# Mixture of experts in one-level Strassen form: raw weight slices of later experts requested at the step where their staging place comes free

## What was changed

Before, SyncE called for raw slice k one step ahead of the unit in which VectorE forms its sums, behind `load_whole` and `store_x` of the same step. After, it calls for slice k in the step after the unit in which VectorE takes the low parts of slice k-2 (the last reader of that staging place), ahead of `load_whole` and `store_x`; slices 8 and 9, the first two, are called for in steps 7 and 8. Within a step the load also stands ahead of the stores of the split parts and of `load_x`. Nothing else differs: the waits in `load_raw`, the units of the sums and splits and all arithmetic are the same. For slice 15 that moves the call from step 26 to step 25; for slice 16, the first of the next expert, from step 39 to step 27.

```diff
             for what, n in zip(("sum", "hi", "lo"), prep_units(k)):
                 prepared[what, n] = k
+
+
+        raw_loads = {}
+        for k in range(NF, NE * NF):
+            n = NF - 1 + k - NF if k < NF + 2 else prep_units(k - 2)[2] + 1
+            raw_loads.setdefault(n, []).append(k)
 
         @block.sync
         def _(sp):
@@ -277,12 +283,12 @@
                 if n == 2:
                     for j in range(2 * (NP - 2)):
                         sp.dma_start(x_copy[j // 2, j % 2], x_dram[j + 4]).then_inc(tokens_copied, 16)
+                for k in raw_loads.get(n, ()):
+                    load_raw(k)
                 if 1 <= g < NP - 1 and f == 0:
                     load_whole(g + 1)
                 if 1 <= g < NP and f == 2:
                     store_x(g)
-                if ("sum", n + 1) in prepared:
-                    load_raw(prepared["sum", n + 1])
                 if ("hi", n - 1) in prepared:
                     store_split_hi(prepared["hi", n - 1])
                 if ("lo", n - 1) in prepared:
```

## What the kernel has to compute

```python
def ref(hidden_states, gating_probs, shared_gate_prob, Wg, Wu, Wd, Sg, Su, Sd):
    h = hidden_states                                  # (64, 64, 256) f32
    g = jnp.einsum('bsd,edf->ebsf', h, Wg)             # 8 experts, D = 256, F = 1024
    u = jnp.einsum('bsd,edf->ebsf', h, Wu)
    expert_outs = jnp.einsum('ebsf,efd->ebsd', jax.nn.silu(g) * u, Wd)
    expert_output = jnp.einsum('be,ebsd->bsd', gating_probs, expert_outs)
    shared = jnp.einsum('bsf,fd->bsd', jax.nn.silu(h @ Sg) * (h @ Su), Sd)
    sg = shared_gate_prob[:, :, None]
    return (1.0 - sg) * expert_output + sg * shared

x = x + ref(x, ...)
```

## Baseline

| | |
|---|---|
| device time, median of 3 runs | 2188.96 us (2188.58 to 2190.08) |
| time of the profiled execution | 2189.35 us |
| its span in the profile | 2187.5 us |
| granted TensorE clock, mean | 0.998 |
| busy: TensorE, VectorE, ScalarE | 2168.6 us (99%), 1451.0 us (66%), 1185.9 us (54%) |
| DMA, share of 16 engines by the main queue | 47.5%, mean 180 GB/s |

### Profiler output for the unedited kernel

The page is one execution under the profiler, slowest core; times in us unless marked ns, Lnnn a source line. Parts: engine busy times, 40 slices in busy tenths (PEclk is TensorE's granted clock), DMA queues, the critical chain, the costliest instruction groups (busy, mean ns, idle before and its releaser), DMA issues.

```text
span 2187.5 us, 27766 instructions
## 1 busy us (share of the span) xinstructions
PE 2168.6 (99%) x9528; PEld 1789.6 (82%) x9528; DVE 1451.0 (66%) x2373; ACT 1185.9 (54%) x2190; POOL 0.2 (0%) x4
## 2 busy tenths in 40 slices
PE   9999899999999999999999999999999999999999
PEld 6888788888888888888888888888888888888887
DVE  8877466676677656766666667665776666765557
ACT  6656455555555555554555555555555455555554
POOL 0000000000000000000000000000000000000000
PEclk9999999999999999999999999999999999999999
DMA  5444743475344733483446634483257435572200
GB/s 215 172 177 176 278 172 140 182 248 216 153 174 163 292 131 122 167 297 157 171 180 219 258 120 170 167 296 151 108 192 275 178 153 192 184 283 91 100 30 39
DMA packets 65789, 393.21 MB, mean 180 GB/s; under 512 B 7472, under 2 KB 7472, under 8 KB 52784
## 3 DMA queue, kind: packets, MB, share of 16 engines
q1 hardware_dynamic: 65504, 390.92, 47.5%
q10 hardware_dynamic: 144, 0.52, 0.1%
HBM read 263.49 MB, written 130.02 MB: 180 GB/s over the span
## 4 chain that ended last, share of the span: by engine, by line
PE 96%; DMA 1%; DVE 1%; ACT 1%; issue 0%; SPq 0%; DVEq 0%; ACTq 0%
PE gu_ps L322 21%; PE gu_ps L324 20%; PE gu_ps L323 20%; PE down_ps L331 12%; PE down_ps L333 12%; PE down_ps L332 12%; DMA stage<-w 1%; ACT xop L431 0%; DVE w_lo L502 0%; ACT h L495 0%; ACT gu_ps L461 0%; DVE stage L502 0%; DVE h_lo L502 0%; DVE u L578 0%; DVE h L620 0%
## 5 line engine op out<-in xcount | busy, mean ns | idle before, releaser
L322 PE MATMUL gu_ps<-xop,w_hi 128*128 128x512 f32 x2016 | 786.7, 390 | 12.5 <-DVE u L606 8.6
L324 PE MATMUL gu_ps<-xop,w_hi 128*128 128x512 f32 x2016 | 784.9, 389 | 0.0
L323 PE MATMUL gu_ps<-xop,w_lo 128*128 128x512 f32 x2016 | 784.8, 389 | 0.0
L606 DVE TENSOR_TENSOR u<-p_sb,gu_ps 128x512 f32<-128x512 f32 x288 | 198.1, 688 | 647.5 <-PE gu_ps L324 646.9
L495 ACT ACTIVATE h<-gu_ps 128x512 f32<-128x512 f32 x288 | 172.3, 598 | 549.0 <-PE gu_ps L324 549.0
L322 PEld LDWEIGHTS gu_ps<-xop,w_hi 128*128 128x128 f32 x2016 | 378.8, 188 | 97.6 <-DVE u L606 9.2
L331 PE MATMUL down_ps<-h_hi,w_hi 128*128 128x512 f32 x1152 | 448.6, 389 | 1.4 <-DVE work L589 0.7
L333 PE MATMUL down_ps<-h_lo,w_hi 128*128 128x512 f32 x1152 | 448.5, 389 | 0.0
L332 PE MATMUL down_ps<-h_hi,w_lo 128*128 128x512 f32 x1152 | 448.4, 389 | 0.0
L324 PEld LDWEIGHTS gu_ps<-xop,w_hi 128*128 128x128 f32 x2016 | 378.8, 188 | 78.9
L323 PEld LDWEIGHTS gu_ps<-xop,w_lo 128*128 128x128 f32 x2016 | 379.0, 188 | 77.7
(11 more groups left out here) (34 smaller groups left out, 526.0 us busy)
## 6 DMA issues: line engine op xcount, KB each, us to landing
xop<-x_scratch SPq DMA_DIRECT2D x32, 3584.0 KB, 13.5
w_scratch<-split SPq DMA_DIRECT2D x128, 576.0 KB, 3.1
w_hi<-w_scratch SPq DMA_DIRECT2D x64, 576.0 KB, 5.2
w_lo<-w_scratch SPq DMA_DIRECT2D x64, 576.0 KB, 7.0
acc_scratch<-out_acc SPq DMA_DIRECT2D x32, 1024.0 KB, 4.9
out_acc<-acc_scratch SPq DMA_DIRECT2D x32, 1024.0 KB
stage<-w SPq DMA_DIRECT2D x72, 384.0 KB, 5.4
x_scratch<-xop SPq DMA_DIRECT2D x4, 3584.0 KB, 13.2
```

Source lines behind the costliest of these rows:

```text
L322: nc.tensor.matmul(out, w_hi[:, s, c], xop[:, x, b, 0], start=first, stop=False, skip_group_check=True)
L323: nc.tensor.matmul(out, w_lo[:, s, c], xop[:, x, b, 0], start=False, stop=False, skip_group_check=True)
L324: return nc.tensor.matmul(out, w_hi[:, s, c], xop[:, x, b, 1], start=False, stop=True, skip_group_check=True)
L606: nc.vector.tensor_tensor(u2[:, n % 2], p7_sb[:], gu_ps[:, BY, :], ALU.add).then_inc(u2_done, 1)
```

## On the chip

About level: a run takes 0.41% less time than it did.

| | before | after |
|---|---|---|
| device time, median of 6 | 2188.77 us (2187.78 to 2190.08) | 2179.58 us (2179.41 to 2179.86, and one of 2405.19) |
| time of the profiled execution | 2189.35 us | 2179.86 us |
| its span | 2187.5 us | 2178.1 us |
| granted TensorE clock, mean | 0.998 | 1.0 |

The ratio is 0.9959 with a 95% interval of 0.9947 to 0.9970: faster by 9.2 us, 0.4%. One of the six executions after ran in a slower state, at a mean granted clock of 0.851, and took 2405.19 us; the interval is of the others. (Six more lines of source stand ahead of the engines' programs, so L606 before is L612 after, L203 is L209, L238 is L244, L247 is L253, L242 is L248 and L231 is L237.)

What follows compares the result with a forecast made beforehand. The prediction took TensorE to bound the kernel. From 2188.96 us it took 10.0 for the hole and added 0.3 for ScalarE's wait: 2179.3 us, between 2177.5 and 2181.8, faster with chance 0.93.

Steps and rivals of the forecast that it cites:

- The bound: TensorE bounds the kernel, busy without a gap from 700 to 1400 us; its largest hole is 7.7 us at 220 us.
- The queue: SyncE's queue: slice 15 landed after 23.1 us behind two 3584 KB transfers; called one step earlier, it lands near 207.
- The price of the hole: Hole at 220 us: two units between adds of u took 25.0 us instead of 14.96, so 10.0 us are lost.
- What is given back: ScalarE may wait 1.5 us for `split` until the high-part store lands at 228.3 us; 0.3 us put on TensorE.
- The other 63 loads: Other loads move too, but all other waits on them in later experts sum to 0.8 us; none reached TensorE.
- The other side: Queue serves the high-part store or slot weights late, ScalarE stalls, a like hole costs all: 2189.5 us; same 0.05, slower 0.02.

## Review

### Why the prediction was right, and where a size was off

**The bound.** The prediction said that TensorE bounds the kernel and that of its few holes the one of 7.7 us, at 220 us, was the one to win. It was right. The main cause of the measured gain of 9.2 us (2188.77 to 2179.58) is that raw slice 15, 384 KB of weights that VectorE needs at 218 us, no longer waits in the DMA queue behind the 3584 KB store of x: with that one load moved and the 63 others in their old places the kernel took 2179.25 us, and with the 63 moved and that one put back 2188.75 us, against 2188.86 us for the kernel before beside them.

**The queue.** The prediction said that slice 15 landed late because two transfers of 3584 KB stood ahead of it. That was right as to the order, but getting ahead of one of the two was worth the whole gain: called for between them, slice 15 landed 15.6 us after its issue, VectorE waited 0.6 us, TensorE not at all, and the kernel took 2179.36 us. Behind both it landed after 23.1 us and VectorE waited 9.0. After the change it landed after 3.1 us, near 205; the prediction had 207. The Trainium skill, page "DMA: Bandwidth & Descriptors", section "Queues, rings and completion order", says that each DMA engine takes the descriptors of a ring in ring order; with the load between the two transfers landing at 218.7 us, behind the one ahead (217.8) and ahead of the one behind (227.3), the trace agrees. The same section warns that this is no promise of completion in order.

**The price of the hole.** The prediction took 10.0 us from the distance of two of VectorE's adds of u, which come once in each unit of work, not the 7.7 us of idle time, and put the rest down to the clock. That step held for the profiled execution: the add came 10.05 us earlier after the change, and the clock row of the stretch reads 1.0 where it had read 0.61. Had the sum used the idle time alone, it would have given 2181.6 us, 2.0 too many. The size was off by little, for a reason of its own: the 10.0 us were read from an execution of 2189.35 us and taken off a median of 2188.96. With slice 15 alone moved, where the trace shows nothing lost, the median is 2179.25, so 9.7 us were to be won from 2188.96, and 9.5 from the 2188.77 of all six executions.

What failed is an idea put to the test afterwards, that the cost beyond the idle time is a fixed 2.3 us or grows with the idle time. It was 3.0 us behind 6.8 us of idle time (the changed kernel with slice 15 put back), 2.3 behind 7.7 (the kernel before) and 1.7 behind 12.8 (slice 15 called for another 15.5 us later), with 13, 9 and 6 matmuls at 1.2 GHz. The Trainium skill, page "TensorE: Matmul & The Clock Gate", Part 1, says that a 512-column matmul starts every 426.7 ns at the low clock. The traces agree with 0.43 us. The same part says that the number of matmuls at the low clock differs between runs of one kernel. The three counts are from one execution each of three kernels, so no run here shows that.

**What is given back.** The prediction foresaw that ScalarE would wait for the store of slice 14's high parts, 1.5 us by its sum, and put 0.3 us of it on TensorE. In the profiled execution, the slowest of the five, the wait was 1.94 us and cost 0.58, twice the term. In the median the term was right: the change is 0.3 us above the kernel with slice 15 alone moved (2179.58 against 2179.25). Of such a wait about the first 1.4 us were free and the rest cost about its full length, by five traces with waits from 0 to 1.94 us and losses from 0 to 0.58. The prediction took the store's landing (228.3 us) as known to a tenth; over seven traces with the store of x ahead of it, it lay between 227.0 and 228.9. With that store issued ahead of the store of x it landed at 219.3 us, ScalarE did not wait and the kernel took 2179.38 us, 0.2 less than the changed kernel. The prediction's sum, 2179.3, came out 0.3 us below the 2179.58 measured, which agrees with the 0.3 us by which its 10.0 exceeds 9.7.

**The other 63 loads.** The prediction gave them nothing, since hardly any wait on them was left. Right to within what the runs resolve: stores and slot loads behind them land 1.5 to 1.7 us later in the median, and from 250 to 1950 us no wait of a compute engine on them shows. Whether they account for the 0.3 us between the whole change (2179.41 to 2179.86) and slice 15 alone (2179.23 to 2179.38) is open beyond the 0.2 us of ScalarE's wait; slice 16's load, the one that falls nearest, is not needed for it, as with that load back in its old place the times still went from 2179.32 to 2179.81.

**The other side.** The strongest case against was that ScalarE would stall in place of VectorE and give everything back. It did wait, but in the profiled executions that cost TensorE 0.58 us, a sixteenth of the 9.4 us by which the spans differ.

### What to carry to other kernels

When one engine is 99% busy, look for its few holes, follow each to the transfer that ended it, and read which large transfer was issued just ahead: a small load that is needed soon belongs ahead of a large store that nobody waits for, even if the two are issued in the same microsecond. Price a hole by the distance of equal instructions on both sides less the undisturbed pitch, not by the idle time, since the clock behind it costs as well, and take that price off the time of the same execution, not off a median. Then look at what else stands behind the large transfer, for it is the next to wait, and find its slack in the consumer.

### What the runs showed that was not expected

- A longer hole had a cheaper restart: 12.8 us of idle time were followed by 6 slow matmuls, 6.8 us by 13, in one execution each. In the kernel with the longest hole the granted clock stood at 0.50 from 225 us on, and TensorE resumed at 233.7.
- With the hole went most of the scatter: the kernel before ran from 2187.27 to 2190.34 us over 13 runs, the change from 2179.41 to 2179.86 but for the one of 2405.19, slice 15 alone from 2179.23 to 2179.38. That the landing time and the count of slow matmuls make that scatter fits the traces, but no run isolates it.
- The store of slice 14's high parts, issued 21.2 us ahead of its reader's need (205.67 against 226.9), still came late behind the 3584 KB store of x, and landed after 13.5 us once it stood ahead of it.
